# Query, key and value weights in pieces of 256 columns by two row blocks, x of both tiles first, constants in one transfer

**Profile.** One profiled execution on the slowest core, in us unless ns is written; L12 is line 12 of the kernel. 1 busy time (PEld: TensorE's weight loads), 2 busy tenths in 40 slices (PEclk: granted clock), 3 DMA queues, 4 the chain that ended last, 5 costly groups with the idle time before them and its releaser, 6 DMA issues.

```text
span 135.2 us, 2134 instructions; the slowest of 8 cores (132.2 to 135.2 us)
## 1 busy us (share of the span) xinstructions
PE 120.0 (89%) x724; PEld 90.8 (67%) x724; DVE 96.2 (71%) x222; ACT 87.4 (65%) x182; POOL 60.4 (45%) x70
## 2 busy tenths in 40 slices
PE   5947399797999999999978999997899999979990
PEld 4735399696867448288866989984375554868880
DVE  0456636699999983667698794799989833586852
ACT  4053947979999999962613188899997695111200
POOL 6303005189454988999993170251357060033000
PEclk9999869999999999999999999999999999999999
DMA  3698860001730254348200000000000000000004
GB/s 86 135 289 260 206 202 5 2 2 43 165 144 5 71 123 118 105 134 185 45 0 0 0 0 5 0 2 2 0 0 0 5 0 0 0 0 0 5 0 155
DMA packets 6427, 8.46 MB, mean 63 GB/s; under 512 B 1040, under 2 KB 3344, under 8 KB 6416
## 3 DMA queue, kind: packets, MB, share of 16 engines
q1 hardware_dynamic: 6416, 8.32, 22.8%
HBM read 7.79 MB, written 0.52 MB: 61 GB/s over the span
## 4 chain that ended last, share of the span: by engine, by line
PE 46%; DVE 19%; ACT 11%; POOL 9%; DMA 6%; issue 3%; SPq 3%; DVEq 0%; ACTq 0%
PE PP L247 40%; DVE NM L737 8%; POOL WQl L165 6%; DMA Land<-in_wqa 6%; ACT QT L568 2%; DVE Qr L712 2%; PE PP L297 2%; ACT QT L480 2%; DVE QT L744 2%; ACT PT L577 1%; ACT Qf L506 1%; SPq L222 1%; PE PP L347 1%; SPq L217 1%; DVE TL L671 1%
## 5 line engine op out<-in xcount | busy, mean ns | idle before, releaser
L737 DVE TENSOR_REDUCE NM<-PP 128x2 f32<-128x512 f32 (+1 forms) x48 | 30.2, 682 | 1.5 <-PE PP L247 1.1
L891 POOL TENSOR_SCALAR_AFFINE_SELECT PT<-PT 128x1024 f32<-128x1024 f32 x16 | 17.5, 1104 | 17.1 <-ACT PT L577 17.0
L577 ACT ACTIVATE PT<-PP 128x1024 f32<-128x1024 f32 x24 | 23.7, 1030 | 1.4 <-PE PP L247 1.1
L247 PE MATMUL PP<-WQh,TH 128*128 128x256 f32 x48 | 15.2, 316 | 5.0 <-DVE TL L671 5.0
L194 POOL TENSOR_TENSOR Qr<-Qf,trig 128x256 f32<-128x256 f32 x8 | 7.1, 894 | 26.5 <-ACT Qf L506 23.1
L247 PE MATMUL PP<-KD,QT 128*128 128x256 f32 (+1 forms) x64 | 16.6, 363 | 1.0 <-ACT QT L480 0.8
L480 ACT ACTIVATE TH<-PP 128x256 fp32r<-128x256 f32 x24 | 8.4, 381 | 12.7 <-PE PP L261 8.2
L247 PE MATMUL PP<-QT,KD 128*128 128x512 f32 x48 | 16.1, 423 | 0.2
L247 PE MATMUL PP<-WQl,TH 128*128 128x256 f32 x48 | 14.1, 293 | 0.0
L247 PE MATMUL PP<-WQh,TL 128*128 128x256 f32 x48 | 14.1, 293 | 0.0
L247 PEld LDWEIGHTS PP<-WQh,TH 128*128 128x128 f32 x48 | 9.8, 204 | 5.9 <-DVE TL L671 3.3
(11 more groups left out here) (88 smaller groups left out, 273.5 us busy)
## 6 DMA issues: line engine op xcount, KB each, us to landing
Land<-in_wqa SPq DMA_DIRECT2D x6, 256.0 KB, 7.6
Land<-in_wqb SPq DMA_DIRECT2D x6, 256.0 KB, 2.6
Land<-in_woa SPq DMA_DIRECT2D x4, 256.0 KB, 4.9
Land<-in_wb SPq DMA_DIRECT2D x4, 256.0 KB, 3.5
Land<-in_wob SPq DMA_DIRECT2D x4, 256.0 KB, 3.1
...
```

The lines of the kernel that those rows point to most:

```text
L247: return w.at(e.matmul(o, lhs, rhs, start=start, stop=stop, skip_group_check=True))
L577: w.at(e.activation(PT[:, n % RING, :], two(t), ACT.Exp, scale=HD ** -0.5)).then_inc(S["probs"], 1)
L737: w.at(e.tensor_reduce(o, bank(t).rearrange("q (j a t) -> q j a t", j=reps, a=2), AX.X, ALU.max)).then_inc(S["maxima"], 1)
L891: w.at(e.affine_select(out=blk, in_=blk, compare_op=ALU.is_ge, fill=0.0, base=0, pattern=[[0, 8], [1, P]], channel_multiplier=-1)).then_in ...
```

**Timings so far.**

| what | before |
|---|---|
| median time of 3 runs | 136.77 us (136.55 to 137.39) |
| the profiled execution | 136.75 us |
| its span | 135.2 us on the slowest core (132.2 to 135.2 us) |
| TensorE busy | 120.0 us (89%) |
| VectorE busy | 96.2 us (71%) |
| ScalarE busy | 87.4 us (65%) |
| GpSimd busy | 60.4 us (45%) |
| the chain that ended last | PE 46%, DVE 19%, ACT 11%, POOL 9%, DMA 6% |

**Computes.**

```python
def _L0_attn_a_ref(x, w_qkv, w_o):
    ...
    qkv = x @ w_qkv
    ...
    xq = _apply_rope(xq)
    xk = _apply_rope(xk)
    keys = jnp.repeat(xk, N_REP, axis=1)
    values = jnp.repeat(xv, N_REP, axis=1)
    scale = 1.0 / jnp.sqrt(jnp.float32(HEAD_DIM))
    scores = jnp.einsum('bhsd,bhtd->bhst', xq, keys) * scale
    ...
    scores = jnp.where(causal, scores, -jnp.inf)
    probs = jax.nn.softmax(scores, axis=-1)
    out = jnp.einsum('bhst,bhtd->bhsd', probs, values)
    out = out.transpose(0, 2, 1, 3).reshape(bs, seq, N_HEADS * HEAD_DIM)
    return out @ w_o
...
def _L0_ffn_ref(x, gate_w, base_w, base_b, lora_A, lora_B):
    ...
    gate_logits = jnp.einsum('bsd,ed->bse', x, gate_w)
    weights, selected = jax.lax.top_k(gate_logits, K)
    weights = jax.nn.softmax(weights.astype(jnp.float32), axis=2).astype(x.dtype)
    result = jnp.einsum('bsd,od->bso', x, base_w) + base_b
    w_full = jnp.sum(jax.nn.one_hot(selected, E, dtype=x.dtype) * weights[..., None], axis=2)
    low = jnp.einsum('bsd,erd->ebsr', x, lora_A)
    lora_out = jnp.einsum('ebsr,eor,bse->bso', low, lora_B, w_full)
    result = result + SCALING * lora_out
    return result
x = x + _L0_attn_a_ref(_layernorm(x, axis=-1), ...)
x = x + _L0_ffn_ref(_layernorm(x, axis=-1), ...)
x = x + _L0_attn_b_ref(_layernorm(x, axis=-1), ...)
x = x + _L0_ffn_ref(_layernorm(x, axis=-1), ...)
```

**Modification.** The key, value and query weights of a layer are laid out anew on the host: a piece is now 256 columns (key/value, first query half, second query half) of two row blocks, with 2 KB rows, for all six pieces. A projection waits for its piece of columns and rows alone. Both tiles' x are the first transfers of SyncE's queue, pieces 0 and 1 are issued by ScalarE, four small constants come in one transfer, and the identity is made on GpSimd. All engines' lists and the banks are written anew, GpSimd's weight subtractions among them. The sums that are computed are the same.

```diff
-KEYS = (0, 1, LAYER_1, LAYER_1 + 1)
+PAIRS = (*range(6), *range(LAYER_1, LAYER_1 + 6))
+TRIG, EXT, PICK, IOTA = 0, 4 * HD, 4 * HD + 4 * EXTRA_W, 4 * HD + 4 * EXTRA_W + REP + 2
+CONST_W = IOTA + E
...
+        trig = const[:, TRIG:EXT].rearrange("p (i k d) -> p i k d", i=2, k=2)
+        ext = const[:, EXT:PICK].rearrange("p (i k d) -> p i k d", i=2, k=2)
+        pick, iota = const[:, PICK:IOTA], const[:, IOTA:CONST_W]
...
         def layer_chunks(wq, wo):
             c = []
-            for h in (slice(0, 2), slice(2, 4)):
-                c.append((wq[P * h.start:P * h.stop, D:QKV_W].rearrange("(c p) n -> p c n", p=P), WQh[:, h, D:QKV_W],
-                          WQl[:, h, D:QKV_W], D))
-            c += [(wq[k * P:k * P + P, 0:D], WQh[:, k, 0:D], WQl[:, k, 0:D], D) for k in range(KC)]
+            for g, cols in enumerate((slice(D, QKV_W), slice(0, 256), slice(256, D))):
+                for h in range(2):
+                    rows, place = slice((2 * g + h) * P, (2 * g + h + 1) * P), (slice(None), slice(2 * h, 2 * h + 2), cols)
+                    c.append((wq[rows, :], WQh[place], WQl[place], D))
...
-        def joint_chunk(s, k, keys):
-
-            return (LAYER_1 if s >= 2 else 0) + (k // 2 if keys else 2 + k)
+            return place.rearrange("p (c n) -> p c n", c=2) if k in PAIRS else place
+
+        def joint_chunk(s, g, h):
+
+            return (LAYER_1 if s >= 2 else 0) + 2 * g + h
...
+            def const_load(name):
+                dst, src = {"const": (const, const_in), "bias": (bias, bias_in), "lowb": (WL, wl)}[name]
+                w.at(e.dma_start(dst[:, :], src)).then_inc(S["c_" + name], 16)
 
             def w_load(k):
                 if k >= LAND:
                     w.wait_ge(*split(k - LAND))
-                w.at(e.dma_start(landing(k), chunks[k][0])).then_inc(S[f"w{k}"], 16)
+                w.at(e.dma_start(Land[:, k % LAND, 0:chunks[k][3]], chunks[k][0])).then_inc(S[f"w{k}"], 16)
...
-            x_load(0); const("iden"); w_load(0); w_load(1); x_load(1); w_load(2); w_load(3); const("trig"); const("ext"); w_load(4)
-            w_load(5); const("pick"); w_load(6); w_load(7); w_load(8); w_load(9); const("lowb")
-            const("iota"); const("bias"); w_load(10); w_load(11); w_load(12); w_load(13); w_load(14); w_load(15)
+            x_load(0); x_load(1); w_load(2); const_load("const"); w_load(3); w_load(4); w_load(5); w_load(6); w_load(7)
+            w_load(8); w_load(9); const_load("lowb"); const_load("bias"); w_load(10); w_load(11); w_load(12); w_load(13); w_load(14); w_load(15)
...
-            def project(s, h, o, cols):
+            def project(s, g, h, o, cols):
 
                 w.wait_ge(S["a_lo"], 2 * s + h + 1)
+                w.wait_ge(*split(joint_chunk(s, g, h)))
                 for k in (2 * h, 2 * h + 1):
-                    w.wait_ge(*split(joint_chunk(s, k, cols.start == D)))
                     for x, wt in ((TH, WQh), (TH, WQl), (TL, WQh)):
                         ins = mm(o, x[:, s % 2, k, :], wt[:, k, cols], k == 0 and x is TH and wt is WQh,
                                  k == KC - 1 and x is TL)
@@ -273,15 +272,15 @@
 
             def kv(s, h, t, *free):
                 released(free)
-                ins = project(s, h, bank(t)[:, 0:QKV_W - D], slice(D, QKV_W))
+                ins = project(s, 0, h, bank(t)[:, 0:QKV_W - D], slice(D, QKV_W))
                 if h:
                     ins.then_inc(S["kv"], 1)
 
-            def q(s, c, t, *free):
-                released(free)
-                for h in range(2):
-                    ins = project(s, h, bank(t)[:, 0:256], slice(256 * c, 256 * c + 256))
-                ins.then_inc(S["q"], 1)
+            def q(s, c, h, t, *free):
+                released(free)
+                ins = project(s, 1 + c, h, bank(t)[:, 0:256], slice(256 * c, 256 * c + 256))
+                if h:
+                    ins.then_inc(S["q"], 1)
...
-            warm(5, 0); a_t(0, 0, 1); a_t(0, 1, 2); warm(2, 0); kv(0, 0, 1, ("a_lo", 1)); kv(0, 1, 1); warm(2, 0)
-            a_t(1, 0, 2, ("a_lo", 2)); a_t(1, 1, 3); kv(1, 0, 4); warm(1, 0); kv(1, 1, 4)
-            q(0, 0, 1, ("v_copy", 1), ("k_copy", 1)); q(0, 1, 5); k_t(0, 1, ("q_copy", 1))
-            q(1, 0, 4, ("v_copy", 2), ("k_copy", 2)); q(1, 1, 5, ("q_copy", 2)); q_t(0, 0, 4, ("q_copy", 3))
...
+            warm(5, 1); warm(2, 4); a_t(0, 0, 1); a_t(0, 1, 0); warm(2, 4); warm(1, 2); a_t(1, 0, 2); a_t(1, 1, 5)
+            kv(0, 0, 7); kv(0, 1, 7); q(0, 0, 0, 3); q(0, 0, 1, 3); q(0, 1, 0, 6); q(0, 1, 1, 6); q(1, 0, 0, 0)
+            q(1, 0, 1, 0); kv(1, 0, 5); kv(1, 1, 5); q_t(0, 0, 7, ("v_copy", 1), ("k_copy", 1)); k_t(0, 2)
+            q(1, 1, 0, 1); q(1, 1, 1, 1); q_t(0, 1, 7, ("q_op", 1)); scores(0, 0, 0, 0, ("q_copy", 3))
+            scores(0, 0, 1, 6); q_t(0, 2, 2); q_t(0, 3, 3); k_t(1, 1, ("q_copy", 4)); scores(0, 1, 0, 4)
...
+            def first_load(k):
+                w.at(e.dma_start(Land[:, k % LAND, 0:chunks[k][3]], chunks[k][0])).then_inc(S[f"w{k}"], 16)
...
-            table(); w_hi(0); a_hi(0, 0, 1); a_hi(0, 1, 2); w_hi(1); w_hi(2); w_hi(3); w_hi(4); ext_set(0)
-            a_hi(1, 0, 2); w_hi(5); a_hi(1, 1, 3); v_copy(0, 1); k_copy(0, 1); w_hi(6); ext_set(1); k_hi(0)
-            v_copy(1, 4); q_copy(0, 0, 1); k_copy(1, 4); w_hi(7); q_copy(0, 1, 5); k_op(0, 0, 1); k_op(0, 1, 1); w_hi(8)
-            w_hi(9); w_hi(10); w_hi(11)
...
+            first_load(0); first_load(1); table(); w_hi(0); w_hi(1); a_hi(0, 0, 1); a_hi(0, 1, 0); w_hi(2); ext_set(0)
+            w_hi(3); a_hi(1, 0, 2); a_hi(1, 1, 5); w_hi(4); v_copy(0, 7); w_hi(5); k_copy(0, 7); w_hi(6)
+            q_copy(0, 0, 3); w_hi(7); ext_set(1); q_copy(0, 1, 6); q_hi(0, 0); k_hi(0); q_copy(1, 0, 0); w_hi(8)
+            q_hi(0, 1); k_copy(1, 5); q_op(0, 0, 7); k_op(0, 0, 2); k_op(0, 1, 2); q_hi(1, 0); k_hi(1)
...
-            a_stats(0); a_norm(0); w_lo(0); a_lo(0, 0, 1); a_lo(0, 1, 2); w_lo(1); a_stats(1); a_norm(1); w_lo(2)
-            w_lo(3); a_lo(1, 0, 2); w_lo(4); a_lo(1, 1, 3); w_lo(5); k_cos(0); k_sin(0); k_roped(0); k_lo(0)
-            q_sin(0, 0); k_cos(1); k_sin(1); k_roped(1); q_roped(0, 0); q_sin(0, 1); q_roped(0, 1); q_lo(0, 0)
-            q_sin(1, 0); k_lo(1); q_lo(0, 1); q_sin(1, 1); q_roped(1, 0); q_roped(1, 1); maxima(0, 0, 0, 4)
...
+            a_stats(0); a_norm(0); w_lo(0); a_stats(1); a_norm(1); a_lo(0, 0, 1); a_lo(0, 1, 0); w_lo(1); w_lo(2)
+            w_lo(3); a_lo(1, 0, 2); w_lo(4); w_lo(5); k_cos(0); k_sin(0); q_sin(0, 0); a_lo(1, 1, 5); k_roped(0)
+            q_roped(0, 0); q_sin(0, 1); q_lo(0, 0); q_roped(0, 1); k_lo(0); q_sin(1, 0); q_roped(1, 0); k_cos(1)
+            k_sin(1); k_roped(1); q_lo(0, 1); q_lo(1, 0); k_lo(1); maxima(0, 0, 0, 0); q_sin(1, 1); maxima(0, 0, 1, 6)
+            q_roped(1, 1); maxima(0, 1, 0, 4); maxima(0, 1, 1, 0); maxima(0, 2, 0, 2); q_lo(1, 1); maxima(0, 2, 1, 3)
...
+                w.at(e.memset(iden[:, :], 1.0)).then_inc(S["iden_ones"], 1)
+                w.wait_ge(S["iden_ones"], 1)
+                w.at(e.affine_select(out=iden[:, :], in_=iden[:, :], compare_op=ALU.is_equal, fill=0.0, base=0,
+                                pattern=[[1, P]], channel_multiplier=-1)).then_inc(S["iden"], 1)
...
-            nm_zero(); ones(); a_rstd(0); a_rstd(1); q_cos(0, 0); q_cos(0, 1); q_cos(1, 0); q_cos(1, 1); w_lo(6)
-            w_lo(7); w_lo(8); w_lo(9); w_lo(10); w_lo(11); causal(0, 0); causal(0, 1); causal(0, 2); causal(0, 3)
-            w_lo(12); causal(1, 0); w_lo(13); causal(1, 1); w_lo(14); w_lo(15); causal(1, 2); w_lo(16); causal(1, 3)
-            w_lo(17); f_rstd(0); w_lo(18); w_lo(19); w_lo(20); w_lo(21); w_lo(22); w_lo(23); w_lo(24)
-            f_rstd(1); w_lo(25); w_lo(26); w_lo(27); a_rstd(2); q_cos(2, 0); a_rstd(3); q_cos(2, 1)
-            q_cos(3, 0); q_cos(3, 1); causal(2, 0); causal(2, 1); causal(2, 2); causal(2, 3); causal(3, 0)
-            causal(3, 1); causal(3, 2); causal(3, 3); f_rstd(2); f_rstd(3)
+            nm_zero(); ones(); a_rstd(0); a_rstd(1); q_cos(0, 0); q_cos(0, 1); q_cos(1, 0); q_cos(1, 1); causal(0, 0)
+            causal(0, 1); w_lo(6); causal(0, 2); causal(0, 3); causal(1, 0); causal(1, 1); w_lo(7); w_lo(8); w_lo(9)
+            causal(1, 2); w_lo(10); w_lo(11); causal(1, 3); w_lo(12); w_lo(13); f_rstd(0); w_lo(14); w_lo(15)
+            w_lo(16); w_lo(17); w_lo(18); w_lo(19); w_lo(20); f_rstd(1); w_lo(21); a_rstd(2); w_lo(22); w_lo(23)
+            q_cos(2, 0); q_cos(2, 1); a_rstd(3); q_cos(3, 0); q_cos(3, 1); causal(2, 0); w_lo(24); causal(2, 1)
+            causal(2, 2); causal(2, 3); causal(3, 0); causal(3, 1); w_lo(25); causal(3, 2); causal(3, 3); w_lo(26)
+            w_lo(27); f_rstd(2); f_rstd(3)
...
-        return np.ascontiguousarray(np.concatenate([q, w[:, D:QKV_W]], axis=1))
+        groups = [x.reshape(2, 2, P, 256).transpose(0, 2, 1, 3).reshape(2 * P, D)
+                  for x in (w[:, D:QKV_W], q[:, 0:256], q[:, 256:D])]
```

(111 more changed lines are left out.)

145 lines of the change are left out of this document (14 added, 131 removed).

**Outcome.** Change in run time: -6.5%.

| what | before | after |
|---|---|---|
| median time | 136.66 us (4 runs, 136.50 to 137.39) | 127.91 us (4 runs, 127.52 to 128.24) |
| ratio to before | 1 | 0.9346 (95% interval 0.930 to 0.9391) |
| span of the slowest core in the profile | 135.2 us | 126.7 us |

What follows compares the result with a forecast made beforehand. The prediction took the first 21 us to be bound by waiting for weights, with VectorE nearly full afterwards. Its sum was 136.8 - 4.5 (start) - 0.75 (middle) = 131.5 us, between 128 and 135.5.

Steps and rivals of the forecast that it cites:

- the step that failed: First layer's start: first queries wait for the sixth weight piece; freed, they reach VectorE at about 16.5 instead of 21.31 us.
- The first term: Kernel start, first layer: first queries reach VectorE some 4.5 us earlier, taken off the 136.8 us.
- two parts: Kernel start: 1 to 1.5 us from earlier landing, 3 to 4 us from key/value and first query half during it.
- the shift is carried on: After the start: VectorE is nearly full (9.74 of 10 us, 40 to 50 us), work unchanged, so the 4.5 us should last.
- The middle: Between the layers: one GpSimd weight piece instead of three between second feed-forward root and next layer's first root; 0.75 us gained.
- The second layer: Second layer's reordered lists: effect taken as nil.
- The feared loss: Middle: four GpSimd subtractions (5.3 us) on the chain, plus 1.5 us from layer two redrawn; about 139 us; slower 0.06.

**Why the prediction was right and wrong.**

**The main cause.** The engines' lists, redrawn so that they could use the weights as these landed, brought most of the 8.75 us. With the new pieces and transfers but all lists as before, the kernel took 135.71 us against 136.76; with the first layer's new lists as well, 130.76 us; with the second layer's too, 127.91 us. So pieces and transfers alone gave 1.05 us, the first layer's new lists with them at least 4.95 us and the second's at most 2.85 us (the splice between the layers costs something of its own). The finer release is part of what the first layer's lists use: with all new lists but every query of the first layer waiting for all six pieces, the kernel took 131.31 us. The new lists on the old pieces were not run. The prediction was right in the direction. It said 131.5 us, between 128 and 135.5; the time is 0.09 us below the lower bound, and the gain 8.75 instead of 5.25 us.

**What brings it: the step that failed.** The prediction took the start to be a wait of the first queries for the sixth piece of their weights. It gave "1 to 1.5 us from the earlier landing and 3 to 4 us" to doing key/value and the first query half while the rest lands. The trace of the kernel before has another path. TensorE's timeline and ScalarE's, core 1:

```profile
15.66 0.49 PE L247 MATMUL PP<-WQh,TH 128*128 128x256 f32 x1 [3.10 <-DVE TL L671]
...
19.15 0.31 PE L247 MATMUL PP<-WQh,TH 128*128 128x256 f32 x1
```

```profile
13.53 0.63 ACT L480 ACTIVATE WQh<-Land 128x512 fp32r<-128x512 f32 x1 [0.34 <-DMA Land<-in_wqa]
...
14.79 0.36 ACT L480 ACTIVATE TH<-PP 128x256 fp32r<-128x256 f32 x1
```

The piece on the chain is the fifth. ScalarE's list rounds it at 13.53 us ahead of the high part of the second tile's tokens (14.79 us), and TensorE idles 3.10 us for that tile's low part, because its key/value product stands ahead of the first queries. The queries begin only at 19.15 us, 2 us after the sixth piece was subtracted (17.14 us), so an earlier release of their weights could give nothing there. With pieces and transfers alone it didn't: the kernel took 135.71 us. With that key/value product put back ahead of the queries in the new kernel (and the tile's low part and copies moved to suit), the time was 130.29 us. Nor was the landing sized right: by the medians of the cores the sixth piece landed at 12.23 instead of 12.81 us, 0.6 us earlier. That it was subtracted 1.79 us earlier must come mostly from ScalarE's and VectorE's lists: with their old lists and the new transfers it was subtracted at 15.80 us, and before at 15.75.

**The first term: near in size, partly by luck.** The prediction took 4.5 us from the start (its own 21.31 less 16.5 us is 4.8). The first query copy ended 4.96 us earlier and the first attention 5.32 us earlier, by the medians of the cores; against the cores that had kept the full clock it is 3.9 and 4.3 us. The size came out near although its two parts did not stand as they were argued. Some of it is ScalarE's list, which no longer rounds weights of the output projection and the gate ahead of the second tile's queries; with those roundings put back there the kernel took 129.53 us.

**The clock: left out.** The prediction read that TensorE was granted 0.69 of its clock from 15.5 to 21 us and gave it no term.

```profile
core 1: 135.2 us, clock 0.987
...
core 5: 132.3 us, clock 1.000
```

These are cores of the kernel before. Core 1's 0.69 is a mean of the 2.4 GHz and 1.2 GHz levels; the 26 matmuls behind the wait took 5.12 us there and 3.58 us on core 5, which kept 1.00. In 19 executions of the kernel before three to seven cores were under 0.99 in each; in four after the change no core's mean was under 0.995. Six more matmuls on zeros in the idle stretch of the old kernel kept all cores at 0.996 or more in six of ten executions, and the median was 135.42 us, 1.3 us less. So about 1.3 of the 8.75 us is the clock. The Trainium skill, "TensorE: Matmul & The Clock Gate", Part 1, says that the clock has two levels and is set by how busy the engine has been recently. The traces agree in that the falls come behind waits (0.62 on a core that had waited 3.46 us in the run with all six pieces awaited) and not where products followed one another. The length of the wait alone does not sort the cores: in the kernel before core 7 waited 2.91 us and kept its clock, and core 3 waited 2.15 us and fell.

**That the shift is carried on: right in the main.** It argued that VectorE is full and its work unchanged. VectorE was as full as before in the stretch with the same work (9.61 of 10 us), and the lead was 5.32 us at the end of the first attention. But what sets the pace there after the change is TensorE: from 22 to 48 us the chain runs over it alone, and it is busy for 10 of 10 us.

**The middle: right in size.** Forecast 0.75 us; the stretch from the first attention's addition to the second layer's first query copy shrank by 1.04 us (22.15 to 21.11). GpSimd's 7.95 us of weight subtractions are gone from the chain there; no run undid them alone.

**The second layer: wrong.** It was taken as nil. The second attention shrank by 1.74 us (32.87 to 31.13 us from its first maximum to its first addition), and TensorE's idle time in it from 1.63 to 0.85 us on the slowest cores. With the old lists from there on the kernel took 130.76 us. This term and the clock, both put at nothing, are most of what took the time out of the range. The feared loss, four of GpSimd's subtractions moved into the middle and a worse second layer, did not come.

**The transfers.** With their old order on one queue the changed kernel took 129.29 us, 1.4 us more. The first tile's statistics ended later than before the change, at 5.95 instead of 4.71 us, and three other large transfers are now issued within 0.5 us of its x, while the second tile's ended at 8.24 instead of 10.09. The Trainium skill, "DMA: Bandwidth & Descriptors", "Issuing engines are not separate DMA queues", says that transfers of all issuing engines run on the same 16 DMA engines and interleave; the two statistics agree.
